# One power of GpSimd over up to three columns in place of three powers of one column

### Which function is being tuned?

```python
x = x + xattn(layernorm(x), ctx)        # 2048 rows, 16 tiles of 128 rows
# inside xattn:
q = layer_norm(q, ln_q_g, ln_q_b)       # one variance per row, over 512 columns
q = softmax(q, axis=-1) * 8.0           # per head of 64
out = einsum(q, ctx_kv)                 # 8 heads
out = layer_norm(out, ln_out_g, ln_out_b) @ Wout
# after it:
x = x + ffn(layernorm(x))
# inside ffn, again over the rows:
xn = x * rsqrt(mean(x * x) + EPS) * norm_weight
logits = xn @ router_w.T + router_b     # then top rows per expert, two matmuls, scatter-add
```

### Which lines change?

Variances of the three kinds of one step go into three columns of one tile, and one power over the columns that are in use writes three columns of another. The power of step i waits for all three variances of that step, and for the readers of the roots of step i - 2. The negated mean has a semaphore of its own. VectorE takes the aggregation of the residual statistics ahead of the low half of the attention outputs.

```diff
+        var = sb("var", [P, 2, 3])
+        root = sb("root", [P, 2, 3])
...
+        ROOT_Q, ROOT_O, ROOT_X = 0, 4, 5
...
             def q_norm(t, p, r):
-                dve.wait_ge(s_rq, t + 1)
+                dve.wait_ge(s_root, t + ROOT_Q + 1)
...
             def residual(t, p, r):
                 dve.wait_ge(s_w, t + 1)
-                dve.wait_ge(s_ro, t + 1)
+                dve.wait_ge(s_root, t + ROOT_O + 1)
...
             def take_logits(t, p, r):
                 dve.wait_ge(s_lg, t + 1)
-                dve.wait_ge(s_r1, 2 * t + 1)
+                dve.wait_ge(s_root, t + ROOT_X + 1)
...
-            steps(NT, [(5, residual), (6, take_logits), (5, x1_stats), (4, o_low), (5, x1_aggr), (3, q_rec),
+            steps(NT, [(5, residual), (6, take_logits), (5, x1_stats), (5, x1_aggr), (4, o_low), (3, q_rec),
...
             def xn_scale(t, p, r):
-                act.wait_ge(s_r1, 2 * (t + 1))
+                act.wait_ge(s_nm1, t + 1)
...
-            def q_root(t, p, r):
-                pool.wait_ge(s_sq, t + 1)
-                pool.wait_ge(s_eps, r + 1)
-                pool.tensor_scalar(varq[:, p, :], sumsq[:, p, :], 1.0 / INNER, epsx[:, t, :], ALU.mult, ALU.add)\
-                    .then_inc(s_var, 1)
-                pool.wait_ge(s_var, t + 1)
-                pool.tensor_tensor(rq[:, p, :], varq[:, p, :], mhalf[:, 0:1], ALU.pow).then_inc(s_rq, 1)
+            def roots(i):
+                tq, to, tx = i - ROOT_Q, i - ROOT_O, i - ROOT_X
+                now = var[:, i % 2, :]
+                some = slice(0 if tq < NT else 1 if to < NT else 2, 3 if tx >= 0 else 2 if to >= 0 else 1)
+                if tq < NT:
+                    pool.wait_ge(s_sq, tq + 1)
+                    pool.wait_ge(s_eps, tq // 2 + 1)
+                    pool.tensor_scalar(now[:, 0:1], sumsq[:, tq % 2, :], 1.0 / INNER, epsx[:, tq, :], ALU.mult, ALU.add)\
+                        .then_inc(s_var, 1)
+                if 0 <= to < NT:
+                    pool.wait_ge(s_osq, to + 1)
+                    pool.tensor_scalar(now[:, 1:2], osq[:, to % 2, :], 1.0 / INNER, EPS, ALU.mult, ALU.add).then_inc(s_var, 1)
+                if tx >= 0:
+                    pool.wait_ge(s_x1stat, 2 * (tx + 1))
+                    pool.tensor_scalar(now[:, 2:3], mv1[:, tx % 2, 1:2], 1.0 + EPS, EPS * EPS, ALU.mult, ALU.add)\
+                        .then_inc(s_var, 1)
+                at_least(pool, s_u, min(tq - 1, NT))
+                at_least(pool, s_x1, min(to - 1, NT))
+                at_least(pool, s_logit, tx - 1)
+                at_least(pool, s_xn, tx - 1)
+                pool.wait_ge(s_var, variances(i))
+                pool.tensor_tensor(root[:, i % 2, some], now[:, some], mhalf[:, 0:1].to_broadcast([P, some.stop - some.start]),
+                                   ALU.pow).then_inc(s_root, 1)
+                if tx >= 0:
+                    pool.wait_ge(s_root, i + 1)
+                    pool.tensor_scalar(nm1[:, tx % 2, :], mv1[:, tx % 2, 0:1], root[:, i % 2, 2:3], -1.0, ALU.mult, ALU.mult)\
+                        .then_inc(s_nm1, 1)
...
-            steps(NT, [(1, q_bias), (4, o_root), (0, q_root), (5, x1_root)],
...
+            for i in range(NT + ROOT_X):
+                if 0 <= i - 1 < NT:
+                    q_bias(i - 1, (i - 1) % 2, (i - 1) // 2)
+                roots(i)
+                if i in beside:
+                    beside[i]()
```

More of the change, by code:

```diff
@@ L115, in xattn_experts @@
         mv1 = sb("mv1", [P, 2, 2])
-        var1 = sb("var1", [P, 2, 1])
-        r1 = sb("r1", [P, 2, 1])
+        var = sb("var", [P, 2, 3])
+        root = sb("root", [P, 2, 3])
         nm1 = sb("nm1", [P, 2, 1])
@@ L199, in xattn_experts @@
         epsx = sba("epsx", [P, NT, 1])
[L200 to L203, removed]
         zq = sba("zq", [P, 2, INNER])
@@ L270, in xattn_experts @@
         s_q = sem("s_q")
-        s_rq = sem("s_rq")
         s_u = sem("s_u")
@@ L282, in xattn_experts @@
         s_osq = sem("s_osq")
-        s_ovar = sem("s_ovar")
-        s_ro = sem("s_ro")
         s_oT = sem("s_oT")
@@ L293, in xattn_experts @@
         s_x1stat = sem("s_x1stat")
-        s_x1var = sem("s_x1var")
-        s_r1 = sem("s_r1")
+        s_root = sem("s_root")
+        s_nm1 = sem("s_nm1")
         s_xn = sem("s_xn")
@@ L875, in q_norm @@
             def q_norm(t, p, r):
-                dve.wait_ge(s_rq, t + 1)
+                dve.wait_ge(s_root, t + ROOT_Q + 1)
                 at_least(dve, s_qT, t - 1)
-                dve.scalar_tensor_tensor(out=zq[:, p, :], in0=Q[p][:, :], scalar=rq[:, p, :], in1=gq[:],
+                dve.scalar_tensor_tensor(out=zq[:, p, :], in0=Q[p][:, :], scalar=root[:, p, 0:1], in1=gq[:],
                                          op0=ALU.mult, op1=ALU.mult).then_inc(s_u, 1)
@@ L929, in residual @@
                 at_least(dve, s_x1st[p], 16 * r)
-                dve.scalar_tensor_tensor(out=x1[:, p, :], in0=W[:, 0:H], scalar=ro[:, p, :], in1=xs[:, t, :],
+                dve.scalar_tensor_tensor(out=x1[:, p, :], in0=W[:, 0:H], scalar=root[:, p, 1:2], in1=xs[:, t, :],
                                          op0=ALU.mult, op1=ALU.add).then_inc(s_x1, 1)
@@ L942, in take_logits @@
                 dve.wait_ge(s_lg, t + 1)
-                dve.wait_ge(s_r1, 2 * t + 1)
-                dve.scalar_tensor_tensor(out=logit[:, :, t], in0=X[:, H:H + E], scalar=r1[:, p, :], in1=rb[:],
+                dve.wait_ge(s_root, t + ROOT_X + 1)
+                dve.scalar_tensor_tensor(out=logit[:, :, t], in0=X[:, H:H + E], scalar=root[:, 1 - p, 2:3], in1=rb[:],
                                          op0=ALU.mult, op1=ALU.add).then_inc(s_logit, 1)
@@ L1235, in xn_scale @@
             def xn_scale(t, p, r):
-                act.wait_ge(s_r1, 2 * (t + 1))
+                act.wait_ge(s_nm1, t + 1)
                 at_least(act, s_xnst[p], 16 * r)
-                act.activation(xn[:, p, :], x1[:, p, :], ACT.Identity, bias=nm1[:, p, :], scale=r1[:, p, :]).then_inc(s_xn, 1)
+                act.activation(xn[:, p, :], x1[:, p, :], ACT.Identity, bias=nm1[:, p, :], scale=root[:, 1 - p, 2:3]).then_inc(s_xn, 1)
             def x1T_copy(t, p, r):
@@ L1371, in x_eps, with variances @@
                     .then_inc(s_eps, 1)
-            def q_root(t, p, r):
-                pool.wait_ge(s_sq, t + 1)
-                pool.wait_ge(s_eps, r + 1)
-                pool.tensor_scalar(varq[:, p, :], sumsq[:, p, :], 1.0 / INNER, epsx[:, t, :], ALU.mult, ALU.add)\
-                    .then_inc(s_var, 1)
-                pool.wait_ge(s_var, t + 1)
-                pool.tensor_tensor(rq[:, p, :], varq[:, p, :], mhalf[:, 0:1], ALU.pow).then_inc(s_rq, 1)
+            def variances(i):
+                return sum(0 <= j - lag < NT for j in range(i + 1) for lag in (ROOT_Q, ROOT_O, ROOT_X))
+            def roots(i):
[25 more added lines that the diff above has]
+                        .then_inc(s_nm1, 1)
             def q_bias(t, p, r):
@@ L1385, in q_bias @@
                 pool.tensor_tensor(zq[:, p, :], zq[:, p, :], bq[:], ALU.add).then_inc(s_zb, 1)
[L1387 to L1391, removed]
             def x_low(b):
@@ L1401, in x_bias @@
                                    bout[:].unsqueeze(1).to_broadcast([P, 2, H]), ALU.add).then_inc(s_xb, 1)
[L1403 to L1412, removed]
             def wq_low():
@@ L1429, in _ @@
                 x_eps(b)
-            steps(NT, [(1, q_bias), (4, o_root), (0, q_root), (5, x1_root)],
-                  {0: lambda: x_low(4), 1: lambda: (x_low(5), x_bias(0)), 3: lambda: x_low(6),
-                   4: lambda: (x_low(7), x_bias(1)), 6: lambda: (x_bias(2), x_eps(5)), 8: lambda: (x_bias(3), x_eps(6)), 9: lambda: x_bias(4),
-                   10: lambda: (x_bias(5), x_eps(7)), 12: lambda: x_bias(6), 13: lambda: x_bias(7)})
+            beside = {0: lambda: x_low(4), 1: lambda: (x_low(5), x_bias(0)), 3: lambda: x_low(6),
+                       4: lambda: (x_low(7), x_bias(1)), 6: lambda: (x_bias(2), x_eps(5)), 8: lambda: (x_bias(3), x_eps(6)), 9: lambda: x_bias(4),
+                       10: lambda: (x_bias(5), x_eps(7)), 12: lambda: x_bias(6), 13: lambda: x_bias(7)}
+            for i in range(NT + ROOT_X):
[4 more added lines that the diff above has]
+                    beside[i]()
             xn_rows = xn_dram.rearrange("b n h -> (b n) h")
```

### What did one profiled run look like?

How to read it: one execution, slowest core, us unless ns; L and a number is a source line. 1 busy time by engine, 2 the same in 40 slices (tenths; PEclk the granted TensorE clock), 3 DMA queues, 4 the chain that set the end, 5 groups by cost and what they waited for, 6 DMA issues and landing times.

```text
span 291.5 us, 5722 instructions
## 1 busy us (share of the span) xinstructions
PE 250.6 (86%) x1902; PEld 226.9 (78%) x1904; DVE 210.1 (72%) x609; ACT 182.9 (63%) x463; POOL 185.3 (64%) x237
## 2 busy tenths in 40 slices
PE   7999998879999989989811138999999999999990
PEld 4689897667899979979700126899999999999980
DVE  0486996679899879789677777346878769696530
ACT  2746876354554754757567710686879799898640
POOL 5450542989889889986559937727385857556322
PEclk9999999999999999999955555999999999999998
DMA  7989200001711111112276662404476777813113
GB/s 220 323 311 378 89 2 0 0 2 39 287 56 55 38 54 57 36 54 75 93 246 223 199 235 52 68 1 56 163 183 208 184 266 177 252 41 38 19 20 36
DMA packets 19681, 35.26 MB, mean 121 GB/s; under 512 B 5442, under 2 KB 15042, under 8 KB 17476
## 3 DMA queue, kind: packets, MB, share of 16 engines
q1 hardware_dynamic: 16068, 30.63, 31.1%
q0 software_dynamic: 3584, 4.26, 9.2%
HBM read 28.53 MB, written 6.36 MB: 120 GB/s over the span
## 4 chain that ended last, share of the span: by engine, by line
PE 49%; POOL 25%; DVE 14%; issue 5%; ACT 2%; DMA 1%; SPq 1%; POOLq 1%; DVEq 0%
POOL zq L1385 7%; PE bank L727 5%; PE bank L729 5%; PE bank L728 5%; PE bank L710 4%; PE bank L712 4%; PE bank L711 4%; POOL xs L1400 4%; DVE hits L987 3%; POOL rq L1381 3%; PE bank L670 3%; POOL ro L1391 2%; POOL r L1409 2%; PE bank L482 2%; POOL nm L1411 2%
## 5 line engine op out<-in xcount | busy, mean ns | idle before, releaser
L1464 POOL DMA_INDIRECT out_dram<-ys,idx x16 | 28.5, 1781 | 37.1 <-DVE ys L1125 35.0
L1101 DVE TENSOR_TENSOR hm_lo<-hm,hm_hi 128x512 fp32r<-128x512 f32 x32 | 22.0, 691 | 23.6 <-ACT hm_hi L1317 22.0
L727 PE MATMUL bank<-w_lo,hm_hi 128*128 128x256 f32 x128 | 37.4, 292 | 0.5 <-DVE hm_lo L1101 0.5
L729 PE MATMUL bank<-w_hi,hm_lo 128*128 128x256 f32 x128 | 36.2, 283 | 0.0
L728 PE MATMUL bank<-w_hi,hm_hi 128*128 128x256 f32 x128 | 36.2, 283 | 0.0
L1219 ACT ACTIVATE qT<-bank 128x512 f32<-128x512 f32 x16 | 9.6, 597 | 31.7 <-PE bank L571 31.7
L710 PE MATMUL bank<-xeT_lo,w_hi 128*128 128x256 f32 x96 | 27.2, 284 | 0.0
L711 PE MATMUL bank<-xeT_hi,w_hi 128*128 128x256 f32 x96 | 27.2, 283 | 0.0
L712 PE MATMUL bank<-xeT_hi,w_lo 128*128 128x256 f32 x96 | 27.2, 283 | 0.0
L1442 POOL DMA_INDIRECT xe<-xn_rows,idx x16 | 18.8, 1178 | 10.7 <-DVE idx L1042 5.7
L727 PEld LDWEIGHTS bank<-w_lo,hm_hi 128*128 128x128 f32 x128 | 24.6, 193 | 0.9 <-DVE hm_lo L1101 0.9
(11 more groups left out here) (220 smaller groups left out, 868.4 us busy)
## 6 DMA issues: line engine op xcount, KB each, us to landing
w<-in_w1T_dram SPq DMA_DIRECT2D x4, 1024.0 KB, 4.9
w<-in_w2T_dram SPq DMA_DIRECT2D x4, 1024.0 KB, 5.8
w_odd<-in_w1T_dram SPq DMA_DIRECT2D x4, 1024.0 KB
w_odd<-in_w2T_dram SPq DMA_DIRECT2D x4, 1024.0 KB, 5.1
w<-in_xT_dram SPq DMA_DIRECT2D x4, 512.0 KB, 9.0
xs<-in_x_dram SPq DMA_DIRECT2D x4, 512.0 KB, 9.9
out_dram<-x SPq DMA_DIRECT2D x16, 128.0 KB, 1.7
xn_rows<-xn SPq DMA_DIRECT2D x16, 128.0 KB, 1.7
```

The lines of the kernel that those rows point to most:

```text
L727: pe.matmul(Y[s][:, 0:H], hm_hi[:, f, col], w2_lo[:, p, f, :], start=(f == 0), stop=False)
L729: mm = pe.matmul(Y[s][:, 0:H], hm_lo[:, f, col], w2_hi[:, p, f, :], start=False, stop=(f == FC - 1))
L1101: dve.tensor_tensor(hm_lo[:, 2 * g:2 * g + 2, :], hm[:, 2 * g:2 * g + 2, :], hm_hi[:, 2 * g:2 * g + 2, :].bitcast(F32), ALU.subtract).then ...
L1464: pool.indirect_dma_start(out_rows, bass.IndirectOffsetOnAxis(ap=idx[:, e, s:s + 1].bitcast(U32), axis=0), ys[:, p, s, :], None, compute_o ...
```

### How long did it take before?

| | |
|---|---|
| median of three runs | 294.43 us |
| profiled execution | 293.29 us, its span 291.5 us |
| PE (TensorE matmul) busy | 250.6 us, 86% |
| DVE (VectorE) busy | 210.1 us, 72% |
| POOL (GpSimd) busy | 185.3 us, 64% |
| ACT (ScalarE) busy | 182.9 us, 63% |
| chain that ended last | PE 49%, POOL 25%, DVE 14%, issue 5% |

### Faster or slower?

The edit saved 0.79% of the run time.

With the change the kernel takes 291.15 us as the median of 12 runs (289.77 to 293.27), against 293.81 us of 12 runs before (292.76 to 294.56). The ratio is 0.9921, with a 95% interval of 0.9904 to 0.9938: faster by 0.8%, where 2.4% were forecast. The time lies inside the stated range of 283.5 to 292.5 us, near its upper end. The profiled execution took 290.67 us, and its span fell from 291.5 to 288.9 us.

The account below looks back on a forecast made before the run. GpSimd was taken to bound the pipeline, with VectorE next at 4.6 us a step against 5.2 us. About eleven full steps at 0.6 us give 6.6 us, plus some tenths: 287.5 us, range 283.5 to 292.5 us.

Parts of the forecast that it names:

- GpSimd set the pace before, and its powers lay on the path: Attention pipeline: GpSimd's three chained root pairs set the pace; removing two 0.55 us powers saves 1.10 us a full step.
- Three columns cost 0.1 us more than one: GpSimd's merged power: working over three columns may give back 0.1 us of the saving.
- The strongest way to the other side: GpSimd's power costs 0.55 us per column, 1.65 us for three; VectorE held 0.5 us more a step; 299 us; slower 0.09.
- GpSimd would need 4.55 us in a step with a residual bias: Attention pipeline: GpSimd's full step with a residual bias falls from about 5.8 us to about 4.55 us.
- the gaps: Short gaps after each dependent GpSimd instruction; about 0.25 us of them would go with the two removed powers.
- VectorE's 4.2 us a step, with some waits 4.6 us, was the next limit: Attention pipeline: VectorE, busy 4.2 us a step, with waits for TensorE and ScalarE makes the new step 4.6 us, against 5.2.
- the four steps: The profiled pipeline steps before the change, 20.74 us in all, from which VectorE's busy 16.72 us was read.
- The query root's new wait for the residual statistics: VectorE has about 2.4 us of other work before the query scaling, so roughly 1 us of variance and power hides.
- The first and last steps would add some tenths: Start and end of the attention pipeline, paced by other engines: some tenths of a us more gain.

### Why the prediction of 287.5 us was wrong

The kernel gained 2.7 us where 6.9 us were forecast. The main cause is that a pipeline step could not fall below about 5.1 us, for two reasons that lie close together: TensorE's turn, the time from one of its instructions to the same one a step later, is 5.21 us back to back, and VectorE and GpSimd block each other in steps with a residual bias. The measure is the ten steps from the start of VectorE's query scaling of tile 5 to that of tile 15. They took 53.9 us before the change and 51.3 us with it. With about 0.8 us of matmuls a step left out of the changed kernel and the residual bias cut to 8 of its 256 columns, so that it no longer blocked VectorE, they took 47.6 us; with only one of these two edits, 50.8 and 51.3 us. That 291.15 us lies inside the stated range is no merit of the working, as neither limit was in it.

- **GpSimd set the pace before, and its powers lay on the path.** Right. With about 0.8 us of matmuls a step left out of the kernel before, its ten steps still took 53.88 us, against 53.92 us. With the change VectorE's query scaling no longer waits for its root from 99 to 129 us, where it had waited 4.0 us. What the prediction did not see is that in a step without a residual bias VectorE's own turn, about 4.57 us, was already as long as GpSimd's 4.58 us. Three of the four such steps among the ten stayed at 4.57 to 4.58 us with the change, so almost all of the gain had to come from the others.
- **Three columns cost 0.1 us more than one.** The price was too low: 0.86 us against 0.55 us, so 0.31 us more. The saving per step was 3 x 0.55 - 0.86 = 0.79 us in powers instead of 1.0 us. The strongest way to the other side, 0.55 us for every column, was further off: the measured 0.16 us for each further column is less than a third of that.
- **GpSimd would need 4.55 us in a step with a residual bias.** This step failed. Such a step took 5.16 us. The power cost 0.21 us more than forecast, the gaps fell by 0.07 us instead of 0.25 us, the negated mean became 0.23 us shorter, and the largest part, 0.46 us in the query bias, came from blocking, which was not foreseen. The powers that went away had kept GpSimd on tiny instructions while VectorE subtracted the maximum. Now the residual bias starts 0.33 us after the power, and the subtraction, an operation with two tensors in SBUF, meets it: 1.26 to 1.45 us instead of 0.68 us in five of ten steps. GpSimd's query bias took 1.65 to 1.74 us instead of 1.28 us in the seven of ten steps in which it started under the subtraction. VectorE's turn grows by this from 4.57 to 5.15 us, so this limit and TensorE's have almost the same height. With a fill of 1.25 us that only writes in place of the residual bias, and the same matmuls left out, the subtraction was back at 0.68 us and the ten steps at 47.9 us instead of 50.8 us. The Trainium skill describes this on the page "SBUF — State Buffer", in the section "Who interferes with whom": a VectorE instruction with two SBUF inputs contends with a GpSimd instruction that reads SBUF and not with one that only writes it, and who comes second blocks fully. The traces agree in the first two points, and in the third but for some 0.1 us: the subtraction, started under the bias, needed another 0.55 us once the bias had ended, where it takes 0.68 us alone.
- **VectorE's 4.2 us a step, with some waits 4.6 us, was the next limit.** This is the step that failed most. TensorE was left out of the sum, as its waits were rolled into 0.4 us, although the windows read beside VectorE's column had it busy for 5.8 us of 5.8 us in two of four steps and for 4.85 us a step in the mean. Over the ten steps before the change it was busy for 52.26 of 53.92 us. Among the four steps it stood still only in the two short ones, 0.6 to 0.8 us in each, and the mean over short and long steps hid how full it was. One turn of its work took 5.21 us after the change, where 4.6 us a step were forecast. With the residual bias cut to 8 columns, so that VectorE was not blocked, the changed kernel's ten steps took 51.27 us, 5.13 us in the mean and 5.20 to 5.23 us in the last five, and TensorE was busy in every bit of them; the kernel before with the same cut ended at 51.38 us. The estimate of 4.6 us for VectorE itself was fair: with both edits its turn was 4.57 us in most steps, and two of the ten held another 1.1 us of statistics.
- **The query root's new wait for the residual statistics hides behind VectorE's other work.** Right for what the traces show: VectorE's wait for roots over the ten steps fell from 6.1 to 1.0 us.
- **The first and last steps would add some tenths.** This step failed too. The profiled executions show 0.66 us gained ahead of the ten steps, but 0.53 us of it lie ahead of the first query scaling, a point that moved between 50.95 and 53.14 us among eight profiled executions with and without the change. Behind the ten steps 0.68 us were lost, and that held in the others too: this part took 162.0 to 162.3 us in three executions without the change and 162.5 to 163.1 us in five with it. About half of the loss, 0.35 us, lies between the last query scaling and the last logits (16.81 us before, 17.16 us after); no run took it apart.

### What carries over to other kernels?

Before you count on a freed engine, work out every other engine's turn, from one instruction to the same one a step later, and take TensorE's too: in the steady part a step is as long as the longest turn, and a mean over short and long steps hides how full an engine is. When instructions go away, look at what the next ones slide under: here small operations had kept a large one of GpSimd from blocking VectorE. And two limits of the same height hide each other, so relieve both at once before you say that neither matters.

### What did the runs show of the hardware?

- GpSimd's power of one, two and three columns over 128 partitions took 0.55, 0.71 and 0.86 us: most of it is paid once.
- The blocking touches small instructions too. GpSimd's negated mean of one column took 0.44 us in the mean before the change, where it ran under VectorE's subtraction (0.50 us at 109.43 us, under a subtraction from 109.11 us on), and 0.26 us after it. VectorE's query scaling, which reads one tensor from PSUM and one from SBUF, ran under the residual bias without loss, 0.74 us.
- With fewer matmuls the granted clock fell. In the changed kernel it was 1.00 from 58 to 74 us. With about 0.8 us of matmuls a tile left out it fell there (window, its us, then busy time of PE, PEld, DVE, ACT, POOL, granted clock, DMA share, GB/s):

```profile
58.00:62.00 4.00, 3.06 (x13) 2.36 (x12) 2.81 (x9) 2.12 (x4) 3.02 (x4) 0.50 0.00 0
62.00:66.00 4.00, 3.77 (x15) 3.04 (x16) 3.20 (x10) 1.03 (x3) 3.81 (x5) 0.64 0.00 0
```

From 58 to 62 us it was 0.50, which is 1.2 of 2.4 GHz, in all four kernels with fewer matmuls and 1.00 in the four with all of them. In this kernel it delayed nothing: from the first query scaling to that of tile 5 it took 23.10 us, against 23.14 us with all matmuls.

- The start of the kernel varied more than the parts compared here. TensorE's first projection of keys took 3.77 us in three of eight profiled executions and 2.04 to 2.46 us in five, and the first query scaling came at 52.69 to 53.14 us in these three and at 50.95 to 51.97 us in the others. Why is not shown. So the ten steps are a cleaner measure of one execution than its whole time.
